# Transposing row maxima as two bf16 halves, and reordering the feed-forward stage between two attentions

### Which function is being tuned?

```python
# x: (16, 256, 128), 16 heads of 8
def attention(x_n):                       # a: causal, no bias; b: full, with biases, gamma and beta
    q, k, v = split_heads(x_n @ W_qkv)
    s = q @ k.T / sqrt(8)                 # a: masked above the diagonal
    p = softmax(s)                        # subtracts the row maximum
    return (p @ v) @ W_out

def ffn(x_n):                             # coupling network on every token, 3 cycles
    gf = sigmoid(mlp3(x_n.mean(tokens)))
    out = x_n
    for _ in range(3):
        tf = sigmoid(gelu(gelu(gelu(out @ w1 + b1) @ w2 + b2) @ w3 + b3) @ w4 + b4)
        c = 0.1 + adaptive_range * ((0.7 * gf + 0.3 * tf) - 0.5) * 2
        out = out + c * twist(out)        # twist permutes and negates quarters of the row
    return out

x = x + attention_a(layernorm(x)); x = x + ffn(layernorm(x))
x = x + attention_b(layernorm(x)); x = x + ffn(layernorm(x))
```

### What does the change do?

Two parts.

Maxima: `max_row` holds -1 instead of 1, in two rows for each head instead of one. VectorE reduces the maxima straight into the fp32 tile `mw` (no `rmax`, no negation). The upper 16 bits of each fp32 word are read as bf16: for a head's first column that is the high part of the maximum, and `spread_maxima` writes the rest (maximum minus high part) as bf16 into the upper half of the next word. `turn_max` then transposes these bf16 values with a bf16 identity. `maxima` waits for the transposition two units back, where `spread_maxima` did.

Feed-forward between the attentions: on all engines, batch 0's steps are placed ahead of batch 1's. On TensorE `layer1(0)` and its gate layer stand before the last `times_v`, the token matmuls are cut in halves and placed between other steps, `layer4(0,1)` stands before `turn(1)`, `turn_u(0,2)` before `layer1(1)`; the transposition of the next layer norm's rows stands before `layer2(1,1)`, and the first q and k of attention b are made by a function that does the products with the high part of x before it waits for the low part. Batch 1's `w0` is copied by ScalarE instead of VectorE. On VectorE `offset(1)` comes after the norm's moments, and `token_coupling(1,1)` and `next_u(1,1)` come after the low parts of the first unit. The number of filler matmuls between the start of the stage and the first scores for maxima goes from 34 to 25, counted from the lists.

```diff
@@ -160,11 +160,14 @@
         q.memset(S["minus_half"][:], -0.5)
         q.memset(S["max_row"][:], 0.0).then_inc(S["zeroed"], 1)
         pool.wait_ge(S["zeroed"], 1)
-        q.affine_select(out=S["max_row"][:], in_=S["max_row"][:], compare_op=ALU.not_equal, fill=1.0,
-                        base=-SL, pattern=[[-DH, HG]], channel_multiplier=1).then_inc(S["max_rowed"], 1)
+        q.affine_select(out=S["max_row"][:], in_=S["max_row"][:], compare_op=ALU.not_equal, fill=-1.0,
+                        base=-SL, pattern=[[-DH, HG]], channel_multiplier=1).then_inc(S["zeroed"], 1)
+        pool.wait_ge(S["zeroed"], 2)
+        q.affine_select(out=S["max_row"][:], in_=S["max_row"][:], compare_op=ALU.not_equal, fill=-1.0,
+                        base=-SL - 1, pattern=[[-DH, HG]], channel_multiplier=1).then_inc(S["max_rowed"], 1)
         q.memset(S["mw"][:], 0.0)
         q.memset(S["vx"][:], 0.0).then_inc(S["zeroed"], 1)
-        pool.wait_ge(S["zeroed"], 2)
+        pool.wait_ge(S["zeroed"], 3)
         for w in range(2):
             ones = S["vx"][:].rearrange("p a t (n e) -> p (a t n) e", e=VB)[:, :, 32 * w + DH:32 * w + DH + 1]
             last = q.memset(ones, 1.0)
@@ -281,8 +284,9 @@
 
     step = Steps()
     ident, ps, X = S["const"]["ident"], S["ps"], S["X"]
-    km, vx, mw, xn, xnT, xh, xl, qk, rmax, probs, os_, rec, y, yT = (S[n] for n in (
-        "km", "vx", "mw", "xn", "xnT", "xh", "xl", "qk", "rmax", "probs", "os", "rec", "y", "yT"))
+    km, vx, mw, xn, xnT, xh, xl, qk, probs, os_, rec, y, yT = (S[n] for n in (
+        "km", "vx", "mw", "xn", "xnT", "xh", "xl", "qk", "probs", "os", "rec", "y", "yT"))
+    halves = mw[:].bitcast(BF16).rearrange("p u t (r two) -> p u t r two", two=2)[:, :, :, :, 1]
     MX = [ps[:, n, :] for n in (0, 1, 4)]
     ST = [ps[:, 2 + n, :] for n in range(2)]
     GEN, O, TAIL = (ps[:, n, :] for n in range(5, 8))
@@ -340,6 +344,26 @@
                 pe.wait_ge(S["xlr"], B + 1)
             pe.matmul(part, wh[:, n, g, :], xl[:, b, :], start=False, stop=True).then_inc(S["gen"], 1)
 
+    def make_qk_from_parts(B, g, banks):
+
+        pe, u, b = nc.tensor, G * B + g, B % NB
+        wh, wl = S["wqkh" + phase(B)], S["wqkl" + phase(B)]
+        pe.wait_ge(S["xhr"], B + 1)
+        pe.wait_ge(S["high_" + phase(B)], 1)
+        for n in (1, 0):
+            part = banks[n][0:SL, n * T:(n + 1) * T]
+            if banks[n] is GEN:
+                wait(pe, S["lo"], 2 * u)
+            pe.wait_ge(S["low_" + phase(B)], 2 - n)
+            pe.matmul(part, wh[:, n, g, :], xh[:, b, :], start=True, stop=False)
+            pe.matmul(part, wl[:, n, g, :], xh[:, b, :], start=False, stop=False)
+        pe.wait_ge(S["xlr"], B + 1)
+        for n in (1, 0):
+            part = banks[n][0:SL, n * T:(n + 1) * T]
+            pe.matmul(part, wh[:, n, g, :], xl[:, b, :], start=False, stop=True).then_inc(S["gen"], 1)
+
+    step.make_qk_from_parts = make_qk_from_parts
+
     def pieces(B):
 
         if causal(B):
@@ -378,7 +402,7 @@
         pe.wait_ge(S["mr"], u + 1)
         wait(pe, S["mrow"], u)
         for t in range(2):
-            last = pe.matmul(TR[SL:P, t * P:(t + 1) * P], mw[:, u % 2, t, :], ident, start=True, stop=True)
+            last = pe.matmul(TR[SL:P, t * P:(t + 1) * P], halves[:, u % 2, t, :], S["ident_h"][:], start=True, stop=True)
         last.then_inc(S["mt"], 1)
 
     def scores(B, g, i):
@@ -571,17 +595,17 @@
         t, heads, keys = pieces(B)[j]
         dve.wait_ge(S["mx"], n + 1)
         if j == 0:
-            wait(dve, S["mr"], u - 1)
+            wait(dve, S["mt"], u - 1)
         cols = (heads.stop - heads.start) * keys
-        dve.reduce_max(rmax[:, u % 2, t, heads], MX[n % 3][:, 0:cols].rearrange("p (i k) -> p i k", k=keys), AX).then_inc(S["red"], 1)
+        dve.reduce_max(mw[:, u % 2, t, :].rearrange("p (i e) -> p i e", e=DH)[:, heads, 0], MX[n % 3][:, 0:cols].rearrange("p (i k) -> p i k", k=keys), AX).then_inc(S["red"], 1)
 
     def spread_maxima(B, g):
 
         dve, u = nc.vector, G * B + g
         dve.wait_ge(S["red"], piece_number(B, g, len(pieces(B)) - 1) + 1)
-        wait(dve, S["mt"], u - 1)
-        o = mw[:, u % 2, :, :].rearrange("p t (i e) -> p t i e", e=DH)[:, :, :, 0]
-        dve.tensor_scalar(o, rmax[:, u % 2], -1.0, None, ALU.mult).then_inc(S["mr"], 1)
+        whole = mw[:, u % 2, :, :].rearrange("p t (i e) -> p t i e", e=DH)[:, :, :, 0]
+        high, rest = (halves[:, u % 2, :, :].rearrange("p t (i e) -> p t i e", e=DH)[:, :, :, n] for n in (0, 1))
+        dve.tensor_tensor(rest, whole, high, ALU.subtract).then_inc(S["mr"], 1)
 
     def keep_causal_dve(B, g):
         dve, u = nc.vector, G * B + g
@@ -864,10 +888,17 @@
         after(dve, uwm, b, 1, 1)
         done(dve.tensor_copy(w0[:, b], UW[b][:, :, 1, :]), b)
 
+    def copy_w_act(b):
+        act = nc.scalar
+        after(act, uwm, b, 1, 1)
+        act.activation(w0[:, b], UW[b][:, :, 1, :], ACT.Identity).then_inc(S["w_copied"], 1)
+
     def next_u(b, k):
 
         dve = nc.vector
         all_done(b)
+        if k == 0 and p == 0 and b == 1:
+            dve.wait_ge(S["w_copied"], 1)
         for t in range(2):
             w_old, u_old = (w0, UW[b][:, t, 0, :]) if k == 0 else (w1, u[:, b, 0, t, :])
             dve.scalar_tensor_tensor(u[:, b, k, t, :], w_old[:, b, t, :], ct[:, b, k, t:t + 1], u_old,
@@ -952,7 +983,7 @@
             last = dve.scalar_tensor_tensor(X[:, n, :], tw[:, n, :], third[:, t:t + 1], base[:, n, :], ALU.mult, ALU.add)
         last.then_inc(updated[b], 1)
 
-    step.offset, step.copy_w, step.combine = offset, copy_w, combine
+    step.offset, step.copy_w, step.copy_w_act, step.combine = offset, copy_w, copy_w_act, combine
     step.next_u, step.next_w, step.first_cycle, step.second_cycle = next_u, next_w, first_cycle, second_cycle
     step.token_coupling, step.two_cycles, step.update = token_coupling, two_cycles, update
 
@@ -1203,43 +1234,42 @@
         def feed_forward(p):
 
             ff, B = ffs[p], NB * p + 1
-            att.times_v(B, G - 1)
             ff.layer1(0)
             ff.gate_layer(0, 0)
+            att.times_v(B, G - 1)
+            ff.layer1_tokens(0, (0,))
             ff.layer2(0, 0)
             ff.gate_layer(0, 1)
             att.turn_o(B)
-            ff.layer1_tokens(0)
             ff.layer3(0, 0)
             ff.gate_layer(0, 2)
+            ff.layer1_tokens(0, (1,))
+            ff.layer4(0, 0)
             att.turn_y(B)
-            ff.layer4(0, 0)
+            busy(0, 1)
             att.project(B)
             ff.turn_u(0, 1)
-            busy(0, 1)
-            busy(0, 1)
+            busy(0, 2)
             ff.layer2(0, 1)
             busy(0, 2)
             ff.layer3(0, 1)
             busy(0, 2)
+            ff.layer4(0, 1)
             ff.turn(1)
-            ff.layer4(0, 1)
             busy(0, 2)
+            ff.turn_u(0, 2)
             ff.layer1(1)
-            ff.turn_u(0, 2)
+            ff.layer2(0, 2)
             ff.gate_layer(1, 0)
-            ff.layer1_tokens(1)
-            ff.layer2(0, 2)
             ff.layer2(1, 0)
+            ff.layer3(0, 2)
             ff.gate_layer(1, 1)
-            busy(0, 1)
-            ff.layer3(0, 2)
             ff.layer3(1, 0)
+            ff.layer4(0, 2)
             ff.gate_layer(1, 2)
-            busy(0, 1)
-            ff.layer4(0, 2)
+            ff.layer1_tokens(1, (0,))
             ff.layer4(1, 0)
-            busy(0, 5)
+            ff.layer1_tokens(1, (1,))
 
         def last_feed_forward():
 
@@ -1316,26 +1346,28 @@
 
         busy(0, 9)
         ffs[0].turn_u(1, 1)
-        busy(0, 2)
+        busy(0, 1)
+        att.turn_x(NB, att.MX[2])
         ffs[0].layer2(1, 1)
-        att.turn_x(NB, att.MX[2])
         busy(2, 1)
+        att.make_qk_from_parts(NB, 0, banks[0])
         ffs[0].layer3(1, 1)
         busy(2, 2)
         ffs[0].layer4(1, 1)
-        busy(2, 2)
-        att.make_qk(NB, 0, banks[0])
-        busy(2, 2)
-        ffs[0].turn_u(1, 2)
+
+        pe.wait_ge(S["lo"], 2 * UNITS + 1)
         att.make_qk(NB, 1, banks[1])
-        ffs[0].layer2(1, 2)
-        busy(2, 1)
+        busy(2, 3)
         att.scores_for_max(NB, 0, 0)
-        ffs[0].layer3(1, 2)
         att.scores_for_max(NB, 0, 1)
         att.scores_for_max(NB, 0, 2)
+        ffs[0].turn_u(1, 2)
+        busy(2, 1)
+        ffs[0].layer2(1, 2)
+        att.scores_for_max(NB, 0, 3)
+        ffs[0].layer3(1, 2)
+        busy(2, 1)
         ffs[0].layer4(1, 2)
-        att.scores_for_max(NB, 0, 3)
         att.make_v(NB)
         att.scores_for_max(NB, 1, 0)
         att.scores_for_max(NB, 1, 1)
@@ -1436,24 +1468,25 @@
             ff.gate_activation(0, 1)
             ff.gelu3(0, 0)
             ff.gate_activation(0, 2)
+            ff.tanh_tokens(0, 0)
             att.copy_yT_act(NB * p + 1)
-            ff.tanh_tokens(0, 0)
             ff.gelu1(0, 1)
             ff.gelu2(0, 1)
             ff.gelu3(0, 1)
             ff.tanh_tokens(0, 1)
             ff.copy(1)
```

(31 more changed lines are left out.)

### What did one profiled run look like?

One profiled execution on the slowest core, in us unless ns is written; L12 is line 12 of the kernel. 1 busy time (PEld: TensorE's weight loads), 2 busy tenths in 40 slices (PEclk: granted clock), 3 DMA queues, 4 the chain that ended last, 5 costly groups with the idle time before them and its releaser, 6 DMA issues. The chain is left out here.

```text
span 151.9 us, 2756 instructions; the slowest of 8 cores (151.0 to 151.9 us)
## 1 busy us (share of the span) xinstructions
PE 136.6 (90%) x946; PEld 85.7 (56%) x955; DVE 108.7 (72%) x294; ACT 92.5 (61%) x221; POOL 55.0 (36%) x102
## 2 busy tenths in 40 slices
PE   6969997999999978999999998799999899999990
PEld 2345765677656645355465665576766556555430
DVE  5589877748775536686689969968996705695793
ACT  7255486768875773354467387586886775255530
POOL 7224046485643780310107953033370150150000
PEclk9999999999999999999999999999999999999997
DMA  3840000000000000000000000000000000000011
GB/s 62 204 148 0 0 4 0 2 0 9 0 0 0 4 0 0 0 4 0 0 0 0 2 0 4 0 0 0 2 4 0 0 4 0 0 0 2 4 35 35
DMA packets 1822, 2.01 MB, mean 13 GB/s; under 512 B 144, under 2 KB 1424, under 8 KB 1808
## 3 DMA queue, kind: packets, MB, share of 16 engines
q1 hardware_dynamic: 1808, 1.83, 4.6%
HBM read 1.57 MB, written 0.26 MB: 12 GB/s over the span
## 5 line engine op out<-in xcount | busy, mean ns | idle before, releaser
L576 DVE TENSOR_REDUCE rmax<-ps 128x2 f32<-128x512 f32 (+1 forms) x56 | 36.4, 685 | 9.0 <-PE ps L372 4.7
L501 ACT ACTIVATE probs<-ps 128x384 f32<-128x384 f32 (+1 forms) x64 | 32.9, 541 | 13.8 <-PE ps L397 7.5
L228 PE MATMUL ps<-zeros_h 128*128 128x512 bf16 x92 | 28.6, 416 | 1.9 <-POOL zeros_h L159 1.4
L655 POOL TENSOR_TENSOR km<-qk,const_in 96x512 fp32r<-96x512 f32 (+1 forms) x14 | 17.5, 1252 | 35.1 <-DVE qk L557 23.0
L368 PE MATMUL ps<-km,qk 96*128 96x512 f32 x56 | 23.2, 459 | 1.3 <-DVE rmax L576 0.5
L419 PE MATMUL ps<-probs,vx 128*32 128x256 f32 (+1 forms) x256 | 17.2, 357 | 0.5 <-DVE probs L593 0.5
L262 POOL TENSOR_TENSOR rstd<-veps,minus_half 128x2 f32<-128x2 f32 x8 | 5.7, 715 | 32.8 <-DVE veps L257 32.6
L400 PE MATMUL ps<-qk,km 128*128 128x256 f32 x64 | 13.4, 306 | 1.4 <-ACT probs L501 1.4
L228 PEld LDWEIGHTS ps<-zeros_h 128*128 128x128 bf16 x99 | 8.8, 106 | 9.9 <-issue 5.1
L664 POOL TENSOR_SCALAR_AFFINE_SELECT probs<-probs 128x256 f32<-128x256 f32 x30 | 11.5, 408 | 6.5 <-ACT probs L501 6.4
L400 PEld LDWEIGHTS ps<-qk,km 128*128 128x128 f32 x64 | 10.0, 189 | 5.6 <-ACT probs L501 2.9
(11 more groups left out here) (149 smaller groups left out, 257.6 us busy)
## 6 DMA issues: line engine op xcount, KB each, us to landing
wf_in<-weights_f SPq DMA_DIRECT2D x1, 436.0 KB, 6.4
wb_in<-weights_b SPq DMA_DIRECT2D x1, 389.0 KB, 6.9
X<-x_in SPq DMA_DIRECT2D x2, 128.0 KB, 4.0
wa_in<-weights_a SPq DMA_DIRECT2D x1, 256.0 KB, 5.2
y_out<-X SPq DMA_DIRECT2D x2, 128.0 KB, 1.8
causal_in<-causal SPq DMA_DIRECT2D x1, 128.0 KB, 5.2
const_in<-const SPq DMA_DIRECT2D x1, 66.5 KB, 3.3
```

The lines of the kernel that those rows point to most:

```text
L228: nc.tensor.matmul(S["ps"][0:rows, bank, :], S["zeros_h"][:, 0:rows], S["zeros_h"][:], start=True, stop=True)
L501: act.activation(probs[:, u % 2, i, 0:cols], ST[i % 2][:, 0:cols], ACT.Exp, scale=scale).then_inc(S["ex"], 1)
L576: dve.reduce_max(rmax[:, u % 2, t, heads], MX[n % 3][:, 0:cols].rearrange("p (i k) -> p i k", k=keys), AX).then_inc(S["red"], 1)
L655: pool.tensor_tensor(km[0:SL, g, 0:n, :], qk[0:SL, g, 1, :].bitcast(F32).unsqueeze(1).broadcast_to([SL, n, T]), S["const"]["head_rows"][0: ...
```

### How long did it take before?

| | |
|---|---|
| time, median of 3 runs | 153.75 us (153.5 to 155.06) |
| profiled execution's own time | 153.58 us |
| its span, slowest core | 151.9 us (151.0 to 151.9 over 8 cores) |
| PE busy | 136.6 us, 90% (filler matmuls L228: 28.6 us) |
| PE weight loads | 85.7 us, 56% |
| DVE busy | 108.7 us, 72% |
| ACT busy | 92.5 us, 61% |
| POOL busy | 55.0 us, 36% |
| granted TensorE clock, the 8 cores | 0.994 to 1.0 |

### Did it help?

Faster: a run takes 3.7% less time than it did.

| | before | after |
|---|---|---|
| time, median | 153.64 us (153.5 to 155.06) | 148.25 us (147.9 to 148.37) |
| ratio | | 0.963, 95% interval 0.957 to 0.969 |
| profiled execution, span | 151.9 us | 146.2 us |
| PE / DVE / ACT / POOL busy | 136.6 / 108.7 / 92.5 / 55.0 us | 131.0 / 108.1 / 93.5 / 55.2 us |

The account below looks back on a forecast made before the run. TensorE was taken to bound both attentions, the order of the lists along batch 0 the stage between. Maxima 3.2 us and middle stage about 2.6 us, together 5.8 us, turn 153.75 into 147.9 us, range 145.8 to 150.8.

Parts of the forecast that it names:

- TensorE bounds the attentions: Both attentions: TensorE is the bound, busy 21.33 of 22 us from 30 to 52 us at full granted clock.
- The size of the transpositions: Maxima of both attentions: a unit's bf16 pair takes 0.15 us instead of 0.55 in fp32, 0.4 us saved a unit.
- What of it lasts: About twelve attention units save 4.8 us, of which 3.2 us last, as TensorE then meets exponentials and masks not ready.
- The three cycles of batch 0: Middle stage: batch 0's steps wait behind others in TensorE's list; reordering returns about 0.8, 0.5 and about 0.8 us.
- the layer norm, q and k: End of middle stage: earlier transposition of normed rows, and q and k started before the low part, give 0.7 us together.
- 0.2 us was taken back: Start of attention b: batch 1's later third cycle, last tanh and Exp table load hold the first maxima's row, costing 0.2 us.
- The way to the other side: Batch 1's coupling behind the first low parts delays its last update by 3 us, attention b begins late: 154.5 us.

### Why was the prediction right, and which of its terms were off?

The main cause. The kernel is 5.4 us faster, 148.25 us where 147.9 was forecast, for two reasons whose gains add up. The transposition of the row maxima as bf16 instead of fp32 saves 3.2 us: the kernel before with the maxima part alone took 150.14 us beside 153.34. The new order of the lists between the attentions, batch 0 ahead of batch 1, saves 2.2 us: that part alone took 151.13 us beside the same 153.34. With everything changed except the type of the transposition, the kernel took 151.12 us, the same as the order alone, so the gain of the maxima part is TensorE's time and not VectorE's.

1. TensorE bounds the attentions: right for the kernel before. It was busy 21.33 of 22 us in attention a, and shorter transpositions shortened both attentions. With fp32 transpositions put back, the stretch of attention a from the first transposition to batch 0's transposed norm was 37.27 us on core 3, as before the change (37.30); with bf16 it is 35.79. In attention b the bound did not stay on TensorE alone, as point 3 shows.

2. The size of the transpositions was off. 0.15 us was estimated for a unit's pair, from a filler matmul of 512 columns that took 0.38 us; but the pair has half of those columns, and half of 0.38 is 0.19 us. The pair takes 0.21 us of the chain, so 0.34 us is saved in a unit and not 0.4. Twelve units then give 4.1 us, not 4.8.

3. What of it lasts: 3.2 us forecast, 3.2 measured (153.34 less 150.14). That these agree is luck: the counted saving was too large, and a larger part of it survived than was assumed. In attention a 1.5 us stayed of 2.0 (six units at 0.34). In attention b, putting fp32 back there alone cost core 3 1.1 us behind the first row of maxima and 0.3 ahead of it, of another 2.0. The reason given in advance, that TensorE would meet exponentials and masks that are not ready, is the smaller part of the loss. On core 3, TensorE's waits for exponentials grew from 1.5 to 1.8 us in attention a and from 1.1 to 1.4 us in attention b; in attention b its wait for the low parts of q and k, which VectorE makes, grew from 0.3 to 0.9 us. There the chain moved to VectorE: 17% of the span where it had 9%, above all the reductions of the maxima (8%) and the low parts of q and k (4%). With fp32 transpositions back in the changed kernel it was 8% again.

4. The three cycles of batch 0 were to become 0.8, 0.5 and 0.8 us shorter, since steps of batch 0 stood in TensorE's list behind others: right in size, and the wait named is there in each. Measured from the copy of batch 0's transposed norm to the tanh that ends each cycle (core 3), the kernel with the maxima part alone has 6.37, 11.42 and 16.97 us and the changed kernel 5.67, 10.20 and 14.79 us: 0.7, 0.5 and 1.0 us for the three cycles. In the first, layer 3 follows the second activation after 0.25 us instead of 1.12. In the second, the tanh waits 0.48 us for TensorE's layer 4 instead of 1.06. In the third, putting batch 1's token matmuls back ahead of layer 2 cost 0.66 us at full clock. Only the third was tested by a run of its own, and none tells how much came from the nine fillers that the new lists lack.

5. The step that failed: the layer norm, q and k were to give another 0.7 us. They did, up to the first scores: on core 3, from batch 0's update of X to the first scores matmul it is 8.41 us, 9.21 in the kernel with the maxima part alone. But the first reduction of these scores comes 9.84 us after the update in both. VectorE's list now has batch 1's coupling, its u and a low part between the last low part of the first unit and the reduction:

```profile
74.92 0.29 DVE L921 TENSOR_SCALAR ct<-tht,ar,off 128x2 f32<-128x2 f32 x1
74.96 1.04 PE L392 MATMUL ps<-km,qk 96*128 96x512 f32 x3
75.24 0.61 DVE L904 SCALAR_TENSOR_TENSOR u_stream<-w_stream,ct,u_stream 128x128 f32<-128x128 f32 x2
...
75.89 0.48 DVE L581 SCALAR_TENSOR_TENSOR qk<-ps,wb_in,qk 32x256 fp32r<-32x256 f32 x1
...
76.39 0.69 DVE L600 TENSOR_REDUCE mw<-ps 128x2 f32<-128x512 f32 x1
```

With the maxima part alone:

```profile
77.74 0.50 PE L372 MATMUL ps<-km,qk 96*128 96x512 f32 x1 [0.15 <-DVE qk L561]
...
78.37 0.69 DVE L580 TENSOR_REDUCE mw<-ps 128x2 f32<-128x512 f32 x1
```

There the first reduction began 0.63 us after the start of its scores matmul (77.74 and 78.37). Here the matmul starts at 74.96 and the reduction at 76.39, 1.43 us later. This is why the order gave 2.2 us and not 2.6: the three cycles gave 2.2, and the 0.7 us was lost at VectorE. The chain of the prediction followed TensorE up to the scores and did not ask what stood next on VectorE.

6. 0.2 us was taken back because ScalarE's last tanh and Exp table load would hold the first row of maxima. A loss of that size is there, but its place is on TensorE: from the first reduction to the row's copy it is 4.42 us, 4.23 with the maxima part alone, and the transposition starts 0.68 us after the maxima are written (79.80 and 80.48), 0.50 us there (81.78 and 82.28). Whether the table load holds the row as well is not shown. The load and the small activation behind it end at 80.79 and the row is copied at 80.81, when its transposition (80.48 and 0.28 us) has just ended as well. From the row to the end the changed kernel is 0.2 us shorter again, 65.39 us for 65.60.

7. The way to the other side was that batch 1's coupling, moved behind the low parts of attention b's first unit, delays attention b by 3 us. The reverse is true. With the coupling put back ahead of these low parts, VectorE waited 1.35 us for batch 1's tanh, TensorE had nothing for 1.8 us, and a core at full clock had a span 1.9 us longer. Batch 1's last update did not become later in the change: on core 3 it starts at 83.32, 3.8 us earlier than before (87.11), and the first row of maxima of attention b is 3.9 us earlier (80.81 for 84.75).

### What carries over to other kernels?

Where an engine is busy 97% of a stretch, count what its small operations cost in their type: a pair of 128-column fp32 matmuls held 0.55 us of the list and its bf16 form 0.21 us, and a value split in a high and a low bf16 part can be transposed in that form. Here about three quarters of the counted saving lasted; the rest ends where the next engine becomes the bound. Read which one that is from the chain and from what TensorE waits for, not from busy shares: in the first half of attention b after the change (85 to 101 us) TensorE was busy 14.11 of 16 us, fillers included, and VectorE 13.26, yet the chain ran mostly through VectorE. When lists are reordered for one chain, follow that chain through all engines up to the next thing that it feeds, since what is won on TensorE can stand still on VectorE one step later.

### What did the runs show of the hardware?

An idle stretch of TensorE of under 2 us can cost more than its own length. In the kernel with batch 1's coupling put back ahead of the low parts, TensorE on core 3 had no work from 73.54 to 75.38 us, and on core 1 it was busy 3.22 of 4 us from 70 to 74 and 2.51 of the next 4. On core 3, busy 3.10 and 2.62 us in the same windows, the granted clock stayed at 1.00, 2.4 GHz; on core 1 of the same execution the windows from 74 to 82 us have 0.57 and 0.58, so most of them ran at 1.2 GHz, and its span was 150.3 us instead of 148.1. The changed kernel, without this gap, kept a mean clock of 0.993 or more on every core of its four executions. With batch 1's token matmuls put back ahead of batch 0's third layer 2, a milder form appeared in every execution: cores at 0.982 to 0.986 mean clock had 147.6 to 147.9 us where their neighbours had 146.6 to 146.9, about 1 us.

The Trainium skill, "TensorE: Matmul & The Clock Gate", section "What's actually happening", says that the clock gate has a throttled state of 1.2 GHz and a full one of 2.4 GHz and that the observation is free-running, not tied to the kernel's start. The traces agree as far as they go: the same instruction list and the same gap fell to the lower clock on one core and not on another.
